# Where the gate units of the delta layer are made: before its scan, or inside the chunk loop

## The chip, the cores and the metric

The program runs on one core of one Trainium2 chip. A core has a matrix engine (TensorE, PE in the rows, with its weight loads as PEld), a vector engine (DVE), a scalar engine (ACT), GpSimd (POOL) and the queues that start transfers (SP for most of them). Each engine works through its own list of instructions in order, and waits on semaphores that other engines count up. The metric is the device time of one execution in microseconds (us), lower is better. The kernel before takes 531.47 us in the median of 3 runs (531.01 to 532.33).

## The reference, cut to what matters

The model has two blocks of cross attention, a recurrent layer and a feed forward part. The change lies in the recurrent layer of the second block, a gated delta rule over 16 heads of 64 channels, with a state S for each head. The batch is 2 and there are 128 tokens.

```python
def _L1_attn_ref(x, ...):                       # x: 2 x 128 x 128, normalised
    q = causal_dwconv_silu(x @ Wq.T, qcw, qcb)  # 1024 channels each
    k = causal_dwconv_silu(x @ Wk.T, kcw, kcb) * SCALE
    v = causal_dwconv_silu(x @ Wv.T, vcw, vcb)
    a = sigmoid(x @ Wa.T + ba)                  # decay of each value channel
    beta = sigmoid(x @ Wb.T + bb)
    def step(S, inp):
        err = einsum('bhij,bhj->bhi', S, kt) - vt
        S = at[..., None] * S - bt[..., None, None] * (err[..., None] * kt[:, :, None, :])
        return S, einsum('bhij,bhj->bhi', S, qt)
    o = scan(step, S0, (q, k, v, a, beta))
    o = (o - mean(o)) / sqrt(var(o) + EPS) * ln_w + ln_b
    g = sigmoid(x @ Wg.T)                       # the gate
    return (o * g) @ Wo.T
x = x + _L1_attn_ref(_layernorm(x), ...)
```

The gate is needed only after the scan. With N for the normalised o, the output is (N * ln_w * g) @ Wo.T + (ln_b * g) @ Wo.T. The kernel computes these two products apart: it calls ln_w * g `gatew` and ln_b * g `gateb`.

## The kernel before, in words

Everything is one launch, written engine by engine, and the order of each engine's instructions is the order of the source. Nothing is scheduled by a tool. The layer before is a cross attention that ends near 236 us of the span. The delta layer then has five stages.

**Units** (from 241 us). The 1024 channels are 8 blocks of 128. A unit is two blocks of products of the weights with the normalised tokens `XT` (L899, 128x256 outputs). A product of FP32 is one instruction in the program, and the trace records it as two. The order is the table `plan`: k and q of a block, then two blocks of a or of g (first a, then g), eight times over, then v in four units. Three banks (4, 5, 7) go round, so a unit's product waits until the unit three before has been read. For k, q and v ACT makes the first tap of the convolution (L1233), DVE adds three more (L1627, six instructions a unit), ACT takes the sigmoid (L1204) and POOL multiplies (L496, called silu here, 24 of them). POOL also makes the running products of the decay between its silus (L507 to L529). For g, ACT takes the sigmoid (L1216), DVE scales it into `gatew` (L1618), ACT scales it into `gateb` (L1223), a ring of two tiles, and PE multiplies that by Wo into bank 6 (L869, `add_gateb`). DVE adds bank 6 to X at the end of the stage (L1635).

**Gram** (`gram`, L882). For each block of k and q, PE makes their products with each other, of a chunk of 16 tokens at a time, when POOL has stored the block.

**Gram parts.** The products are cut in three BF16 parts, four quarters x = 0 to 3: ACT copies part 0 (L1244), DVE takes the rest (L1649, `gram_rest`), ACT copies part 1 (L1250), DVE takes part 2 (L1659).

**Turn and spread.** PE turns eight tiles at a time (L927, `turn_gram`, 16 groups), DVE and ACT take turns in copying them (L1666, L1254), PE spreads them over all lanes by a product with the 48x128 matrix `lanes` (L940, `spread_gram`), and DVE and ACT store the rows (L1684 and L1686, L1270 and L1271). Meanwhile POOL scales v by beta (L539), splits the decay of a chunk (L543 to L546) and fills `pre` (L547).

**Chunks and end.** DVE inverts the block diagonals (`invert`, from L287 on), and then chunks 0 to 7 follow. Inside a chunk DVE works row by row, and PE prepares the next state, turns k (`turn_k`, L957), waits for DVE's `a1_xd`, turns the scaled errors (L1015), and multiplies (L1025, L1037, L1047). After the last chunk come means and variances (L1062), the gate (L1839), the output product (L1069) and its addition to X (L1860).

`fill` (L704) issues products of the identity with itself (128x512) whose result nobody reads.

## Time and profile before

| | |
|---|---|
| median of 3 runs | 531.47 us (531.01 to 532.33) |
| the profiled execution | 534.42 us |
| its span, first to last instruction | 532.6 us |
| busy PE / DVE | 414.1 us (78%) / 411.3 us (77%) |
| busy ACT / POOL | 182.2 us (34%) / 169.5 us (32%) |
| mean granted clock of TensorE | 0.784 |
| chain that ended last | DVE 44%, PE 36%, issue 6%, ACT 5% |

Start times in the rows are microseconds from the first instruction. The granted clock is a share of full speed: 1.00 is 2.4 GHz, 0.50 is 1.2 GHz, and a value between is a stretch that holds both. In a timeline row the bracket says how long the engine was idle just before, and whose work ended that. A product waits at the position where it stands in PE's list, and everything behind it waits too.

### The profile page before, as it was taken

The page shows a single profiled execution, that of the slowest core. Times are in us where ns is not written, and L with a number is a line of the kernel's source. Part 1 is how long each engine was busy: PE and PEld are TensorE (multiplying, and loading weights), DVE is VectorE, ACT ScalarE, POOL GpSimd, SP SyncE. Part 2 cuts the span into 40 slices and gives each one's busy share as a digit, 9 for nine tenths or more (in the row PEclk, how much of TensorE's full clock was granted, in tenths as well). Part 3 has the DMA queues.
Part 4 walks back from the last instruction along what each step waited for, and adds up shares of the span by engine and source line. Part 5 has one row for each costly group of instructions (what it writes and reads, how often), then busy time and mean ns, then how long its engine had stood idle before and what let it go on. Part 6 is the DMA issues. An engine that isn't in the chain of part 4 may idle for free.

```text
span 532.6 us, 11963 instructions
## 1 busy us (share of the span) xinstructions
PE 414.1 (78%) x5031; PEld 255.9 (48%) x5031; DVE 411.3 (77%) x888; ACT 182.2 (34%) x351; POOL 169.5 (32%) x207
## 2 busy tenths in 40 slices
PE   4868999999987887897962891639887696959873
PEld 2623555555434433375751450526655464545651
DVE  5746899999158776436997459899899999999846
ACT  2501777777710111317964244121311203110101
POOL 4870030000000000002899626751573295052000
PEclk9968999999989998898995555555555755558988
DMA  6999930000090000000000000000000000000000
GB/s 229 285 273 257 209 102 2 1 3 2 9 386 3 1 1 1 0 1 0 4 3 1 0 2 0 2 1 1 2 1 3 2 2 1 2 2 0 1 0 10
DMA packets 8286, 24.09 MB, mean 45 GB/s; under 512 B 650, under 2 KB 2826, under 8 KB 7850
## 3 DMA queue, kind: packets, MB, share of 16 engines
q1 hardware_dynamic: 7386, 20.20, 12.3%
q10 hardware_dynamic: 848, 3.15, 2.5%
q8 instruction: 39, 0.64, 0.5%
q14 instruction: 13, 0.11, 0.1%
HBM read 16.53 MB, written 6.82 MB: 44 GB/s over the span
## 4 chain that ended last, share of the span: by engine, by line
DVE 44%; PE 36%; issue 6%; ACT 5%; DMA 4%; POOL 4%; SPq 0%; ACTq 0%; POOLq 0%; DVEq 0%
PE banks L690 6%; PE banks L676 6%; DMA k_parts_dram<-arena 4%; DVE arena L302 3%; PE banks L652 3%; DVE Qf L1720 3%; DVE wqk L1723 3%; DVE u1T L1705 3%; PE banks L927 2%; PE banks L838 2%; DVE arena L1727 2%; DVE arena L1627 1%; PE banks L940 1%; PE banks L853 1%; DVE attT L1706 1%
## 5 line engine op out<-in xcount | busy, mean ns | idle before, releaser
L1379 DVE TENSOR_REDUCE mx<-banks 128x2 f32<-128x1024 f32 x64 | 77.1, 1222 | 20.8 <-PE banks L652 19.8
L1147 ACT ACTIVATE PT<-banks 128x512 f32<-128x512 f32 x128 | 69.6, 595 | 44.0 <-PE banks L676 23.7
L704 PE MATMUL banks<-identb 128*128 128x512 bf16 x249 | 58.3, 387 | 0.0
L496 POOL TENSOR_TENSOR ctxT<-arena 128x256 f32<-128x256 f32 x16 | 11.6, 731 | 104.3 <-ACT arena L1204 103.6
L676 PE MATMUL banks<-Qst,arena 128*128 128x256 bf16 x256 | 40.4, 276 | 2.2 <-ACT PT L1147 1.9
L690 PE MATMUL banks<-PT,arena 128*32 128x128 f32 x1024 | 41.6, 280 | 0.1
L704 PEld LDWEIGHTS banks<-identb 128*128 128x128 bf16 x249 | 24.5, 100 | 28.0 <-issue 3.4
L1627 DVE SCALAR_TENSOR_TENSOR arena<-banks,wa1s,arena 128x254 f32<-128x254 f32 (+2 forms) x72 | 30.8, 474 | 3.6 <-ACT arena L1233 2.8
L690 PEld LDWEIGHTS banks<-PT,arena 128*32 128x32 f32 x1024 | 24.2, 110 | 14.8 <-issue 14.3
L652 PE MATMUL banks<-arena,Qst 64*128 64x512 bf16 x128 | 25.6, 397 | 4.5 <-DMA arena<-k_parts_dram 4.5
L1015 PE MATMUL banks<-cst,early 128*128 128x128 f32 x28 | 7.7, 432 | 27.2 <-DVE early L1714 27.2
L676 PEld LDWEIGHTS banks<-Qst,arena 128*128 128x128 bf16 x256 | 20.2, 99 | 17.5 <-issue 8.3
L974 PEld LDWEIGHTS banks<-work,arena 32*64 32x64 f32 x384 | 19.4, 205 | 14.1 <-issue 13.9
L1287 ACT ACTIVATE Qst<-banks 128x1024 f32<-128x1024 f32 x6 | 6.2, 1025 | 58.5 <-PE banks L983 58.5
L310 POOL TENSOR_TENSOR arena<-arena,att 128x1024 f32<-128x1024 f32 x4 | 8.1, 2036 | 54.5 <-DVE att L1706 54.5
L927 PE MATMUL banks<-identb,arena 128*48 128x128 bf16 x128 | 16.3, 312 | 11.7 <-ACT arena L1250 11.7
L1101 ACT ACTIVATE XT<-banks 128x256 f32<-128x256 f32 x6 | 2.3, 384 | 61.7 <-PE banks L617 61.7
L480 POOL MEMSET arena<- 128x1280 f32 x1 | 1.2, 1170 | 66.6 <-PE banks L690 66.6
L957 PE MATMUL banks<-cst,ctxT 128*64 128x128 f32 x48 | 12.3, 407 | 11.7 <-ACT arena L1278 7.7
L974 PE MATMUL banks<-work,arena 32*64 32x64 f32 x384 | 21.4, 297 | 0.0
L927 PEld LDWEIGHTS banks<-identb,arena 128*48 128x48 bf16 x128 | 12.8, 154 | 17.4 <-ACT arena L1250 11.8
L302 DVE TENSOR_TENSOR arena<-arena 128x768 f32<-128x768 f32 (+2 forms) x22 | 20.9, 1001 | 0.0
(376 smaller groups left out, 930.8 us busy)
## 6 DMA issues: line engine op xcount, KB each, us to landing
arena<-k_parts_dram ACTq DMA_DIRECT2D x3, 768.0 KB
arena<-k_parts_dram SPq DMA_DIRECT2D x3, 768.0 KB
ctxT<-ctxT_dram SPq DMA_DIRECT2D x4, 512.0 KB, 6.8
arena<-ctx_dram SPq DMA_DIRECT2D x1, 2048.0 KB, 7.6
arena<-w_a_dram SPq DMA_DIRECT2D x1, 2048.0 KB, 12.1
k_parts_dram<-arena SPq DMA_DIRECT2D x2, 768.0 KB, 4.6
k_parts_dram<-arena SPq DMA_DIRECT2D x3, 512.0 KB, 6.4
k_parts_dram<-arena SPq DMA_DIRECT2D x1, 1536.0 KB, 16.5
```

Of the source, the lines that this page charges most:

```text
L302: return eng.tensor_tensor(PQ[R].rearrange("p (b i) r s -> p b i r s", b=B), V[c % 2][R].rearrange("p (b i) s -> p b i s", b=B)[:, :, :, N ...
L652: i = pe.matmul(banks[:, 2 * (m % 2) + hh, :], Qst[half, pair, hh, b, :], Kst[half, pair, SK * b + 512 * c:SK * b + 512 * (c + 1)], start= ...
L676: m = pe.matmul(banks[:, 4 + n % 2, 256 * i:256 * (i + 1)], Kst[:, pair, SK * b + P * k:SK * b + P * (k + 1)], Qst[:, pair, :, b, :], star ...
L690: m = pe.matmul(banks[32 * j:32 * (j + 1), 6, 0:P], V0[:, v:v + 32], PT[:, n % 4, P * j:P * (j + 1)], start=(k == 0), stop=(k == KT - 1))
L704: pe.matmul(banks[:, bank, :].rearrange("p (n q) -> p n q", n=4), identb[:, :], identb[:, None, :].to_broadcast([P, 4, P]), start=True, st ...
L927: i = pe.transpose(half_banks[0:48, (4, 5, 0, 1)[g % 4], P * t:P * (t + 1)], Gp[:, 2 * b + c4, CH * n2 + 8 * half + t, :, :].rearrange("p ...
L974: i = pe.matmul(banks[64 * hp:64 * hp + 64, 4 + b, 64 * blk:64 * blk + 64], kN[rows, P * blk + 64 * hp:P * blk + 64 * hp + 64], DUt[rows, ...
L1147: act.activation(PT[:, n % 4, :], banks[:, 4 + n % 2, :], ACT.Exp).then_inc(s["probs"], 1)
L1379: dve.tensor_reduce(mx[:, m // 8, 2 * (m % 8):2 * (m % 8) + 2], banks[:, 2 * (m % 2):2 * (m % 2) + 2, :], AX_X, ALU.max).then_inc(s["max_r ...
L1627: i = dve.scalar_tensor_tensor(y[:, :, k:P], z[:, :, 0:P - k], cw[:, 4 * c8 + 3 - k:4 * c8 + 4 - k], y[:, :, k:P], ALU.mult, ALU.add)
L1705: link(dve.tensor_tensor(turned, T, y[:, :, None, :].to_broadcast([P, 16, 4, 4]), ALU.mult))
L1720: link(dve.tensor_tensor(Pr.rearrange("p (b i) r s -> p b i r s", b=B), split(V[c % 2][R])[:, :, :, None, :].to_broadcast([P, B, 8, 4, n]) ...
```

## The change

The g units leave `plan`, so their eight products, sigmoids and scalings leave the first stage. They are now made in the chunk loop: two in chunk 4, two in chunk 5 and four in chunk 6 (`GATES`), each as one product into the free half of bank 1, a sigmoid and two scalings, all three on ACT. A product waits for the sigmoid of the one before (`a1_gate`). `gateb` has a place for all eight blocks and its 16 products with Wo stand right ahead of the 16 of the output, which accumulate on top of them. DVE's addition L1635 is gone. Since `XT` must live longer, `inv2` moves to a free part of `early`.

ACT copies the four quarters of the Gram products ahead of its last two sigmoids. POOL makes seven of its decay products after the last silu and not between the silus, and waits for the four Gram parts (`a1_g3`) before it scales v. PE issues 46 unread products after the last Gram product, and 5 more ahead of the first spread.

```diff
+        gateb = kq[:, :, 0:4, :, :, :].rearrange("p i c b n t -> p i (c b n t)")
+        GATES = {4: range(0, 2), 5: range(2, 4), 6: range(4, 8)}
@@ gpsimd
-                if m == 13:
-                    plink(pool.tensor_copy(suf[:, :, 2], a1x[:, :, 3]))
...
             pool.wait_ge(s["a1_silu"], 24)
-            pool.wait_ge(s["a1_gateb"], 8)
-            pool.wait_ge(s["a1_gate"], 8)
-            pool.wait_ge(s["a1_gateb_used"], 8)
             plink(pool.memset(inv[0][:, :, :, :], 0.0))
             pool.memset(inv[0][:, :, :, 0:16:5], 1.0).then_inc(s["a1_blank"], 1)
+            plink(pool.tensor_copy(suf[:, :, 2], a1x[:, :, 3]))
+            plink(pool.tensor_tensor(suf[:, :, 1], a1x[:, :, 2], a1x[:, :, 3], ALU.mult))
+            plink(pool.tensor_tensor(suf[:, :, 0], a1x[:, :, 1], suf[:, :, 1], ALU.mult))
+            plink(pool.tensor_copy(pre[:, :, 4], cumx[:, :, 0, 4]))
+            for k in (1, 2, 3):
+                plink(pool.tensor_tensor(pre[:, :, 4 * k + 4], pre[:, :, 4 * k], cumx[:, :, k, 4], ALU.mult))
             pool.wait_ge(s["a1_beta"], 1)
+            pool.wait_ge(s["a1_g3"], 4)
@@ tensor
+            fill(46, 6)
...
             def spread_gram(g):
+                if g == 0:
+                    fill(5, 6)
                 pe.wait_ge(s[read[g % 2]], g // 2 + 1)
-                if g == 0:
-                    pe.wait_ge(s["x_ready"], 2)
...
                 turn_k(c, 1)
+                for i8 in GATES.get(c, ()):
+                    pe.wait_ge(s["a1_kn_in"], 3 * c + 1)
+                    if i8 >= 1:
+                        pe.wait_ge(s["a1_gate"], i8)
+                    pe.matmul(banks[:, 1, 256:512], wgo[:, P * i8:P * (i8 + 1)], XT[:, :], start=True, stop=True
+                              ).then_inc(s["a1_gpsum"], 1)
                 pe.wait_ge(s["a1_xd"], c + 1)
...
+            pe.wait_ge(s["a1_gateb"], 8)
+            pe.wait_ge(s["a1_skT_read"], NC - 1)
+            for b in range(B):
+                for i8 in range(8):
+                    pe.matmul(banks[:, 5 + b, 0:P], gateb[:, i8, P * b:P * (b + 1)],
+                              wgo[:, 1024 + P * i8:1024 + P * (i8 + 1)], start=(i8 == 0), stop=False)
             pe.wait_ge(s["a1_og"], 1)
@@ scalar
-            sigmoid(22)
-            sigmoid(23)
             for x in range(4):
                 ...                             # part 0 of the Gram products
+            sigmoid(22)
+            sigmoid(23)
...
                 copy_k(c, 1)
+                for i8 in GATES.get(c, ()):
+                    gate_t = gatew[:, :, i8, :]
+                    act.wait_ge(s["a1_gpsum"], i8 + 1)
+                    act.activation(gate_t, banks[:, 1, 256:512]..., ACT.Sigmoid).then_inc(s["a1_gate"], 1)
+                    act.wait_ge(s["a1_gate"], i8 + 1)
+                    act.activation(gateb[:, i8, :]..., gate_t, ACT.Copy, scale=...lnb...).then_inc(s["a1_gateb"], 1)
+                    act.wait_ge(s["a1_gateb"], i8 + 1)
+                    act.activation(gate_t, gate_t, ACT.Copy, scale=...lnw...).then_inc(s["a1_gatew"], 1)
                 act.wait_ge(s["a1_xdT"], c + 1)
@@ vector
-            dve.wait_ge(s["a1_gateb_used"], 8)
-            dve.tensor_tensor(X[:, :, :], X[:, :, :], banks[:, 6, 0:256]..., ALU.add).then_inc(s["x_ready"], 1)
...
+            dve.wait_ge(s["a1_gatew"], 8)
```

**PE, end of the units, before.** L899 are the last v products, L882 the Gram products, L927 the turns, L940 the first spread.

```order
L899 MATMUL banks<-XT,arena 128x256 [waits a1_conv,a1_lin]
L899 MATMUL banks<-XT,arena 128x256
L882 MATMUL banks<-ctxT 32x32 [waits a1_silu]
L882 MATMUL banks<-ctxT 32x32 x31
L927 MATMUL banks<-identb,arena 48x128 [waits a1_g3,a1_g2]
```

The same place of the changed kernel, whose lines L880, L863, L904 and L917 are those four, and L694 is `fill`.

```order
L880 MATMUL banks<-XT,arena 128x256 [waits a1_conv,a1_lin]
L880 MATMUL banks<-XT,arena 128x256
L863 MATMUL banks<-ctxT 32x32 [waits a1_silu]
L863 MATMUL banks<-ctxT 32x32 x31
L694 MATMUL banks<-identb 128x512 x46
L904 MATMUL banks<-identb,arena 48x128 [waits a1_g3,a1_g2]
L904 MATMUL banks<-identb,arena 48x128 x7
L904 MATMUL banks<-identb,arena 48x128 [waits a1_g3,a1_g2]
L904 MATMUL banks<-identb,arena 48x128 x7
L904 MATMUL banks<-identb,arena 48x128 [waits a1_g3,a1_g2]
L904 MATMUL banks<-identb,arena 48x128 x7
L694 MATMUL banks<-identb 128x512 x5
```

The turns now stand behind 46 products that nobody reads, and the first spread behind 5 more.

**POOL, from the last silu, before.** L496 are the silus, L536 and L537 blank `inv`, L539 scales v.

```order
L496 TENSOR_TENSOR arena<-arena 128x8x2x16 [waits a1_sig] x3
L536 MEMSET arena 128x2048 [waits a1_gate,a1_gateb_used,a1_gateb,a1_silu]
L537 MEMSET arena 128x128x4 [waits pool_steps]
L539 TENSOR_TENSOR arena<-arena 128x2048 [waits a1_beta]
L543 CAST early<-arena 128x16x8
```

The changed kernel there: L498 are the silus, L521 to L526 the seven decay products, L529 scales v.

```order
L498 TENSOR_TENSOR arena<-arena 128x8x2x16 [waits a1_sig] x8
L519 MEMSET arena 128x2048 [waits a1_silu]
L520 MEMSET arena 128x128x4 [waits pool_steps]
L521 COPY arena<-arena 128x512
L522 TENSOR_TENSOR arena<-arena 128x512 [waits pool_steps]
L523 TENSOR_TENSOR arena<-arena 128x512 [waits pool_steps]
L524 COPY arena<-arena 128x128 [waits pool_steps]
L526 TENSOR_TENSOR arena<-arena 128x128 [waits pool_steps] x3
L529 TENSOR_TENSOR arena<-arena 128x2048 [waits a1_g3,a1_beta,pool_steps]
L533 CAST early<-arena 128x16x8
```

The silus stand together, and the scaling of v has moved behind seven instructions and the wait for the Gram parts.

**PE in chunk 6, before.** L974 and L983 end the new state, L995 are products of k with the next chunk, L1015 turns the errors.

```order
L995 MATMUL banks<-ctxT 32x32 [waits a1_kn_in]
L995 MATMUL banks<-ctxT 32x32 x31
L1015 MATMUL banks<-cst,early 128x128 [waits a1_abc_in,a1_xd]
L1015 MATMUL banks<-cst,early 128x128 x3
```

The changed kernel there (L972 and L998 are those two, L992 is the gate's product).

```order
L972 MATMUL banks<-ctxT 32x32 [waits a1_kn_in]
L972 MATMUL banks<-ctxT 32x32 x31
L992 MATMUL banks<-XT,PT 128x256 [waits a1_gate,a1_kn_in] x4
L998 MATMUL banks<-cst,early 128x128 [waits a1_abc_in,a1_xd]
L998 MATMUL banks<-cst,early 128x128 x3
```

Four products, each with a wait on ACT, stand ahead of the turn of the errors.

## Rows read from the trace of the kernel before

**Rows 1.** The page's second part, granted clock in 40 slices of the span.
```profile
PEclk9968999999989998898995555555555755558988
```
**Rows 2.** The chain of waits, 290 to 317 us (start, length, what).
```profile
290.26 4.60 issue
...
295.32 0.47 PE banks L940
...
314.92 0.98 PE banks L940 x2
...
316.77 1.66 DVE arena L287
```
**Rows 3.** Groups by line and form, DVE, 243 to 290 us (busy us, mean ns).
```profile
L1618 DVE TENSOR_SCALAR arena<-arena,wa1s 128x256 f32<-128x256 f32 x8 | 5.1, 682 | 0.0
```
**Rows 4.** Timeline of the units, 252 to 273 us (start, length, what).
```profile
252.90 1.97 PE L899 MATMUL banks<-XT,arena 128*128 128x256 f32 x8 [0.19 <-DVE arena L1627]
...
255.96 2.68 DVE L1627 SCALAR_TENSOR_TENSOR arena<-banks,wa1s,arena 128x254 f32<-128x254 f32 x6 [0.16 <-ACT arena L1233]
...
259.97 0.73 POOL L496 TENSOR_TENSOR ctxT<-arena 128x256 f32<-128x256 f32 x1 [1.42 <-ACT arena L1204]
...
271.66 0.73 POOL L496 TENSOR_TENSOR ctxT<-arena 128x256 f32<-128x256 f32 x1
...
272.44 0.76 PE L882 MATMUL banks<-ctxT 64*32 64x32 f32 x64 [0.33 <-POOL ctxT L496]
```
**Rows 5.** Windows: stretch, length, busy PE, PEld, DVE, ACT, POOL, granted clock, DMA.
```profile
288.70:291.50 2.80, 2.73 (x24) 2.50 (x24) 2.60 (x3) 1.22 (x2) 2.80 (x2) 0.50 0.00 0
291.50:295.30 3.80, 0.00 (x0) 0.00 (x0) 3.80 (x3) 0.00 (x0) 3.80 (x2) 0.92 0.00 0
295.30:316.00 20.70, 20.68 (x120) 11.82 (x120) 7.27 (x32) 7.77 (x31) 5.91 (x5) 0.50 0.00 1
```
**Rows 6.** Timeline of DVE and POOL, 281 to 298 us.
```profile
281.97 0.41 DVE L1635 TENSOR_TENSOR X<-X,banks 128x256 f32<-128x256 f32 x1
...
289.35 0.68 DVE L1659 TENSOR_TENSOR arena<-arena 128x512 bf16<-128x512 f32 x1
289.43 4.95 POOL L539 TENSOR_TENSOR arena<-arena 128x2048 f32<-128x2048 f32 x1
...
290.19 4.74 DVE L1659 TENSOR_TENSOR arena<-arena 128x512 bf16<-128x512 f32 x1 [0.17 <-ACT arena L1250]
...
297.71 3.72 POOL L547 TENSOR_TENSOR arena<-arena 128x1536 f32<-128x1536 f32 x1
```
**Rows 7.** Groups by line and form, POOL, 243 to 303 us.
```profile
L521 POOL TENSOR_TENSOR arena<-arena 128x512 f32<-128x512 f32 x1 | 2.2, 2153 | 0.0
```
**Rows 8.** Timeline of the last stretch of fills behind the chunks.
```profile
484.10 8.37 PE L704 MATMUL banks<-identb 128*128 128x512 bf16 x38
```
**Rows 9.** Timeline at the turn of the errors, chunks 4, 5 and 6.
```profile
423.24 1.12 PE L1015 MATMUL banks<-cst,early 128*128 128x128 f32 x4 [3.42 <-DVE early L1714]
...
447.06 1.11 PE L1015 MATMUL banks<-cst,early 128*128 128x128 f32 x4 [2.47 <-DVE early L1714]
...
464.92 0.65 ACT L1290 ACTIVATE arena<-banks 64x256 f32<-64x256 f32 x2
...
467.80 1.11 PE L1015 MATMUL banks<-cst,early 128*128 128x128 f32 x4 [2.95 <-DVE early L1714]
```
**Rows 10.** Groups by line and form, ACT, 243 to 290 us.
```profile
L1223 ACT ACTIVATE arena<-arena,wa1s 128x256 f32<-128x256 f32 x8 | 3.6, 501 | 0.1
...
L1216 ACT ACTIVATE arena<-banks 128x256 f32<-128x256 f32 x8 | 2.7, 381 | 1.6 <-PE banks L899 1.6
```
**Rows 11.** Timeline of the output products, and of L869 in the first stage.
```profile
269.32 1.05 PE L869 MATMUL banks<-PT,arena 128*128 128x128 f32 x8
...
504.56 2.32 PE L704 MATMUL banks<-identb 128*128 128x512 bf16 x10
...
509.26 5.47 PE L1069 MATMUL banks<-PT,arena 128*128 128x128 f32 x32 [2.37 <-DVE arena L1839]
```

More of the change, by code:

```diff
@@ L224, in perceiver_kernel @@
         inv1, inv2 = (a.rearrange("p (x n) -> p x n", n=2)
-                      for a in (XN[:, :, :].rearrange("p b t -> p (b t)"), XT[:, :]))
+                      for a in (XN[:, :, :].rearrange("p b t -> p (b t)"), early[:, 1920:2176]))
         inv3, inv4 = q1T[:, 0:P], q1T[:, P:2 * P]
@@ L255, in perceiver_kernel @@
         for i in range(8):
-            units += [[("k", i), ("q", i)], [("ag"[i // 4], 2 * (i % 4)), ("ag"[i // 4], 2 * (i % 4) + 1)]]
+            units += [[("k", i), ("q", i)]]
+            if i < 4:
+                units += [[("a", 2 * i), ("a", 2 * i + 1)]]
         for i in range(0, 8, 2):
@@ L863, in _ @@
             pe.wait_ge(s["in_wa1"], 32)
-            def add_gateb(k):
-                pe.wait_ge(s["a1_gateb"], k + 1)
-                for b in range(B):
-                    m = pe.matmul(banks[:, 6, P * b:P * (b + 1)], gateb[:, k % 2, P * b:P * (b + 1)],
-                                  wgo[:, 1024 + P * k:1024 + P * (k + 1)], start=(k == 0 and b == 0),
-                                  stop=(k == 7 and b == 1))
-                m.then_inc(s["a1_gateb_used"], 1)
             def gram(blk):
@@ L896, in _ @@
                 for name, i in unit:
[L897 removed]
+                    w = wa1s[:, WA1S["b"]] if name == "b" else \
                         wa1[:, 1024 * "qkva".index(name) + P * i:1024 * "qkva".index(name) + P * (i + 1)]
@@ L903, in _ @@
                     gram(i - 3)
-                if name == "g" and i >= 2:
-                    add_gateb(i - 2)
-                    add_gateb(i - 1)
                 if name == "v" and i == 0:
-                    add_gateb(6)
-                    add_gateb(7)
                     gram(5)
@@ L1068, in _ @@
                 for i8 in range(8):
-                    i = pe.matmul(banks[:, 5, P * b:P * (b + 1)], O1[:, b, i8, :],
-                                  wgo[:, 1024 + P * i8:1024 + P * (i8 + 1)], start=(i8 == 0), stop=(i8 == 7))
+                    i = pe.matmul(banks[:, 5 + b, 0:P], O1[:, b, i8, :],
+                                  wgo[:, 1024 + P * i8:1024 + P * (i8 + 1)], start=False, stop=(i8 == 7))
             i.then_inc(s["a1_y"], 1)
@@ L1859, in _ @@
             Xf = X[:, :, :].rearrange("p b d -> p (b d)")
-            link(dve.tensor_tensor(Xf, Xf, banks[:, 5, 0:256], ALU.add))
+            link(dve.tensor_tensor(X[:, :, :], X[:, :, :], banks[:, 5:7, 0:P], ALU.add))
             layer_norm(X, XN, s["xn_ready"])
```

41 lines of the change are left out of this document (7 added, 34 removed).

## Prediction, written before the changed kernel was run

> **What bounds the kernel now.** I read the granted clock first [rows 1]. It stands at half speed in nearly all slices from the middle of the span to slice 36, that is from about 280 us on. Then the chain of waits: between the end of the units and the first chunk it passes through a stretch of 4.60 us given as "issue", and then through PE's turns and spreads from 295.32 to 315.90 [rows 2]. The windows say what that stretch is: PE is busy for 20.68 of 20.70 us at a clock of 0.50, while DVE and ACT have 7.3 and 7.8 us of work in it [rows 5]. So it is bound by PE, and PE runs at half speed. The "issue" of 4.60 us is explained by the timeline: the last L1659, which takes 0.68 us elsewhere, takes 4.74 us, and POOL's scaling of v (L539, 4.95 us) runs over the same time [rows 6]. Both read two operands from SBUF. I read this as DVE held up by POOL. Inside the chunks DVE's row work is the chain, and PE waits 2.5 to 3.4 us for it at the turn of the errors [rows 9].
>
> The sum below is made in the profiled execution (534.42 us, span 532.6). It is 2.95 us above the median of 531.47. I take the difference worked out here off both.
>
> **Units.** DVE loses eight L1618, 5.1 us [rows 3]. That much doesn't come off, because POOL is behind it. The silus from the ninth on (start 259.97) run with a decay product between each pair and no gap, up to the 14th, which ends at 272.39. The Gram product behind it waits for that [rows 4], and two v units are queued behind that Gram product on PE. The changed kernel keeps the decay products up to this silu. It starts the ninth about 1.3 us earlier, since ACT's four gate instructions and PE's two no longer stand ahead of its sigmoid, and the 14th ends near 271.1. From there: the Gram product 0.8 to 1.1 us, two products at 0.5 us warm [rows 4] or 1.0 us at the halved clock, ACT's two taps 1.0, two units of DVE at 2.67 each [rows 4]. That gives 279.2 to 280.6. I take 280.1, for 282.4 now, the end of L1635 [rows 6]: a gain of 2.3 us here. I lean to the slow end because PE now has gaps near 3 us while it waits for POOL, and the clock may fall in them.
>
> **Gram parts.** Now this takes from 282.4 to 294.9 [rows 6]. The changed kernel makes part 0 ahead of the last sigmoids, so DVE starts its rests at once (two L1649, 1.3 us), waits for two sigmoids and one L1250 on ACT, and then runs four L1659 at 0.68 and two rests at 0.69 in alternation with ACT: about 5.9 us, done at 286.0. POOL's scaling waits for it, so the 4.06 us above the plain 0.68 are gone. POOL now runs two other reads of two operands in that time, near 2 us at the most [rows 7]. One collision could cost that much.
>
> **What is late next is PE.** Its last Gram product ends near 276.0. Then come 46 fills at 0.22 us each (8.37 us for 38) [rows 8], 10.1 us, to 286.1. 24 turns took 2.73 us at half speed [rows 5], 1.4 to 2.7, and five fills 1.1. The first spread starts near 289.3, instead of 295.32: 6.0 us earlier. The fills, and not the parts, set this start.
>
> **Turns and spreads.** The term that decides. 20.6 us for 16 groups are 1.29 us a group now. At the full clock the lower end is half of it, 0.64. What hangs on the weight loads does not all halve, and DVE and ACT need at least 7.3 and 7.8 us together with their hand-overs, so I take 0.80 a group, 12.8 us. The upper end is the present 20.6. With 12.8 the last spread is at 302.1, and DVE could begin `invert` at 303.0, after the same 0.87 us as now [rows 2].
>
> Does the clock stay up? The 24 first turns, behind a long idle time of PE, ran at 0.50. After them it was up (0.92 mean of the next 3.8 us), though PE did nothing in these [rows 5]. It then dropped, and the dense mix of turns and spreads did not bring it back in 20 us [rows 5]. So turns count as work for the clock, and the mix was not enough to raise it from the lower level. In the changed kernel it need only hold the upper level, straight behind 46 dense fills. In other stretches of this trace the upper level outlasted gaps. I expect it to hold.
>
> The Trainium skill ("TensorE: Matmul & The Clock Gate", Part 4: PE-mode transpose) says against this that the full clock does not engage for transposes, as they do not count as busy. By that rule two thirds of this mix would be nothing, and the clock would fall soon after the fills. The first half of the trace's evidence disagrees with it (a rise behind 24 turns alone), the second half agrees.
>
> **POOL as the new neighbour.** After the last silu (near 282.1) it has 2.8 us of blanks, the seven decay products (2.15 us for the dearest [rows 7], the other six between 0.4 and 1.2, some 6.9 in all), v at 4.3 to 4.95, and from L543 to the end of L547 7.06 us (294.38 to 301.43) [rows 6]. That ends at 303.4. DVE's `invert` reads two operands from SBUF, so L547 would hold it to 303.4 instead of 303.0. Start of `invert` 303.4 instead of 316.77: **the gain up to the chunks is 13.4 us.**
>
> The Trainium skill ("SBUF — State Buffer", the notes under the port diagram) calls this an exclusive lock between a DVE instruction with two SBUF inputs and a GpSimd one that reads SBUF. L1659 at 4.74 us agrees. If no such lock held at `invert`, the sum would be 0.4 us better.
>
> **The chunks.** A gate costs one product (0.49 us at the full clock, 8 records in 1.97 us for four products [rows 4]; 0.98 at the half clock) and on ACT 0.38 + 0.50 + 0.50 us [rows 10]. The next product waits for the sigmoid, so a gate takes the larger of 0.98 + 0.1 + 0.38 = 1.46 and ACT's 1.38 and some hand-over: 1.45 us either way. The path is PE's turn of the errors. Behind it on PE stand L1025 and L1037, on ACT the copy of the errors, and DVE waits for the same turn.
> - Chunk 4: n gates delay PE by (n - 1) x 1.45 + 0.98 = 2.4 us for two. PE idles 3.42 there [rows 9]. Nothing.
> - Chunk 5: 2.4 against 2.47 of idle time. Nothing, at the most 0.3 by ACT.
> - Chunk 6: four gates, 3 x 1.45 + 1.0 = 5.35 us, and they start only when ACT has copied L1290, at 465.6. They end at 470.9, the turn started at 467.80 [rows 9]. **A loss of 3.1 us**, all of it on DVE's path. Bounds: 0 if the four fit, 5 if each hand-over costs half a microsecond more.
>
> **The end.** The fills end at 506.88. The 16 new products are 32 records, at 1.05 us for 8 [rows 11] 4.2 us, to 511.1. The output products start at 509.26 now. They took 5.47 us with a part of it at the half clock. Warm they take 4.2, so they end at 515.3 instead of 514.73: a loss of 0.6 us, between 0 and 2.7 (the whole delay with the clock still down, and the half-clock price).
>
> **Sum.** 13.4 - 3.1 - 0.6 = 9.7 us. 534.42 becomes 524.7 for a profiled execution, 531.47 becomes **521.8 us**.
>
> **Rivals.**
> - *The clock falls in the spread.* The rule above and the 20 us at 0.50 speak for it, the rise behind 24 turns against. The first spread stays at 289.3, the turns and spreads take 20.6, `invert` starts at 310.8, gain 6.0. Less 3.7: 2.3 us, 529.2 us.
> - *The unread products run at the half clock and push the turns back.* This is the slower side. 46 fills at twice 0.22 are 20.2 us, from 276.0 to 296.2. 24 turns at half speed end at 298.9, the five fills at 301.1, later than 295.32 by 5.8. The spread then takes its 20.6. With the 3.7 of chunks and end: 9.5 slower, 541.0 us. Even with a clock that comes up after a third of the fills the start is lost, not the spread. It decides from about 30 cold fills on. Against it: fills brought the clock back within some 3 us wherever they stand in the trace.
> - *Less in the way than I think.* 0.70 us a group, the units at 279.2 and PE with them, no collision at `invert`: 1.6 + 0.9 + 0.4 = 2.9 us better, if POOL, too, is done by then. POOL ends only 0.9 us earlier, so I count 519.
> - That the gates do not leave the path at all would be the sum without the first term (2.3), which the fills' start hides anyway: the same 521.8. So the removed gate work alone is worth almost nothing, because PE's fills end when they end.
>
> **Chances.** Forecast 0.62, less in the way 0.11, clock falls 0.20, cold fills 0.07. A difference of 0.3% (1.6 us) is about what a measurement of this kernel can tell from no change. Faster by more: the first two and most of the third, 0.87. Within: 0.06. Slower: 0.07. The range of the likeliest case alone is 519 to 525 (0.70 to 0.95 us a group, the gates of chunk 6 between 2 and 5). To hold eight in ten it has to take in most of the third: 517 to 529.5.
>
> **What would show it.** Right: a granted clock near 1.00 in the stretch of turns and spreads, and a pair of groups in about 1.6 us there. L1659 at about 0.7 us four times. DVE's first row of `invert` held by POOL's L547 (L537 in the changed kernel). An idle time of DVE near 3 us more in chunk 6 that PE's turn ends, and none in chunk 5. Wrong: a clock of 0.50 in the spread (529), `invert` later than 305, chunk 4 or 5 longer than now, or a first spread later than 292.

## The result

| | before | changed | ratio |
|---|---|---|---|
| median, run side by side | 531.90 us (4 runs, 531.01 to 532.78) | 521.00 us (4 runs: 515.70, 519.88, 522.12, 525.43) | 0.9755, 95% interval 0.9718 to 0.9793 |
| the same kernel measured again | 532.79 us | 523.28 us (6 runs, 519.65 to 526.91) | 0.9808, 0.9759 to 0.9857 |
| profiled execution | 534.42 us, span 532.6 | 515.70 us, span 513.9 | |
| mean granted clock | 0.784 | 0.84 | |

The changed kernel is 1.9 to 2.5% faster, for 1.8% predicted (521.8 us). Here and below, the ratios leave out executions over 1.5% above the fastest of their kernel (here 525.43), and the medians leave out none. The executions of the changed kernel lie 10 us apart, and the profiled one was the shortest, so its profile has to be read with that in mind.

The granted clock first, part 2 of the changed kernel's page. It answers to [rows 1].

```profile
PEclk9969999999999997999869965557566575768998
```

Counted from 0, half speed began in slice 21 before and lasted to slice 35 with one break. Now slices 21 and 22 (269.8 to 295.5 us) are at the upper level. They hold the unread products, the first turns and most of the spread. The windows of that stretch answer to [rows 5] (columns as there).

```profile
276.00:281.90 5.90, 5.90 (x28) 2.55 (x26) 5.30 (x10) 3.02 (x6) 5.51 (x5) 1.00 0.00 0
281.90:284.60 2.70, 2.70 (x30) 1.76 (x29) 1.56 (x3) 0.59 (x1) 2.54 (x3) 1.00 0.00 0
284.60:297.20 12.60, 12.39 (x121) 7.38 (x120) 6.90 (x33) 7.22 (x32) 12.00 (x11) 1.00 0.01 2
```

The same 16 groups take 12.6 us at 1.00, for 20.7 us at 0.50. PE's timeline of the changed kernel shows how it comes there, with no idle time from the last Gram product (L863) on: fills (L694), 24 turns (L904), five fills, first spread (L917).

```profile
271.25 0.76 PE L863 MATMUL banks<-ctxT 64*32 64x32 f32 x64
271.93 10.10 PE L694 MATMUL banks<-identb 128*128 128x512 bf16 x46
281.97 1.52 PE L904 MATMUL banks<-identb,arena 128*48 128x128 bf16 x24
283.42 1.25 PE L694 MATMUL banks<-identb 128*128 128x512 bf16 x5
284.60 0.39 PE L917 MATMUL banks<-arena,lanes 48*128 48x512 bf16 x1
```

DVE's and POOL's timeline of the changed kernel answers to [rows 6]. L1639 is the last Gram part (L1659 before), L537 the filling of `pre` (L547 before), L289 the first row of `invert` (L287), L1685 the first row of chunk 0.

```profile
280.43 0.68 DVE L1639 TENSOR_TENSOR arena<-arena 128x512 bf16<-128x512 f32 x1
281.28 1.34 DVE L1639 TENSOR_TENSOR arena<-arena 128x512 bf16<-128x512 f32 x1 [0.17 <-ACT arena L1226]
...
295.97 3.72 POOL L537 TENSOR_TENSOR arena<-arena 128x1536 f32<-128x1536 f32 x1
...
297.49 2.39 DVE L289 COPY arena<-arena 128x192 f32<-128x192 f32 x1
...
304.97 0.43 DVE L1685 TENSOR_TENSOR u1T<-arena 128x256 f32<-128x256 f32 x1
```

The last part takes 1.34 us, not 4.74. DVE's first row of `invert` takes 2.39 us and ends 0.19 us after POOL's L537 (299.69). POOL is the new neighbour on the path.

**Where the time is.** I measure from the last turn of x into `XT` ahead of the delta layer (PE, 240.05 in the kernel before), to the start of chunk 0, to the turn of the errors of chunk 6, to the turn of X behind the layer. "Again" is the profiled execution (522.79 us) of the second measurement of the changed kernel.

| us | before | changed | changed, again |
|---|---|---|---|
| start to the turn of x | 240.05 | 235.98 | 237.04 |
| to chunk 0 | 82.67 | 68.99 | 69.24 |
| to the errors of chunk 6 | 145.08 | 144.91 | 150.09 |
| to the turn of X | 50.65 | 49.85 | 50.45 |

Ahead of the turn of x no instruction differs. Over the fourteen traces of this study, all of kernels alike in this stretch, it comes between 235.98 and 241.22: 5 us of difference that belong to no change. Without the head start in it the gain is 14.7 us in the first trace of the changed kernel and 8.6 us in the second. Of the 6.0 us between the two, 5.2 lie in the chunks.

### The profile page after: what moved, and what is told of

It is laid out like the page before. It is cut to its first block, busy times and chain, and to the rows that moved or that the text cites. A ratio compares the mean times of both kernels' runs of the same rounds, so it can differ in the third digit from the quotient of the medians.

```text
span 513.9 us, 12052 instructions
## 1 busy us (share of the span) xinstructions
PE 401.6 (78%) x5080; PEld 244.2 (48%) x5082; DVE 404.4 (79%) x879; ACT 186.5 (36%) x359; POOL 169.2 (33%) x207
## 3 DMA queue, kind: packets, MB, share of 16 engines
q1 hardware_dynamic: 7386, 20.20, 12.8%
## 4 chain that ended last, share of the span: by engine, by line
DVE 43%; PE 41%; issue 5%; ACT 4%; DMA 4%; POOL 3%; SPq 0%; ACTq 0%; POOLq 0%
PE banks L680 7%; PE banks L666 6%; PE banks L694 5%; DMA k_parts_dram<-arena 4%; DVE arena L304 3%; DVE Qf L1700 3%; PE banks L642 3%; DVE wqk L1703 3%; DVE u1T L1685 3%; DVE arena L1707 2%; PE banks L904 2%; DVE arena L1610 2%; PE banks L880 2%; PE banks L843 1%; PE banks L828 1%
## 5 line engine op out<-in xcount | busy, mean ns | idle before, releaser
L694 PE MATMUL banks<-identb 128*128 128x512 bf16 x300 | 70.4, 389 | 0.0
L694 PEld LDWEIGHTS banks<-identb 128*128 128x128 bf16 x300 | 29.5, 101 | 34.3 <-issue 4.3
L498 POOL TENSOR_TENSOR ctxT<-arena 128x256 f32<-128x256 f32 x16 | 11.5, 729 | 100.0 <-ACT arena L1193 99.4
L998 PE MATMUL banks<-cst,early 128*128 128x128 f32 x28 | 7.7, 431 | 31.3 <-DVE early L1694 31.3
L880 PE MATMUL banks<-XT,arena 128*128 128x256 f32 x64 | 20.4, 468 | 2.9 <-DVE arena L1610 2.9
L998 PEld LDWEIGHTS banks<-cst,early 128*128 128x128 f32 x28 | 5.1, 216 | 34.9 <-DVE early L1694 34.9
L934 PE MATMUL banks<-cst,ctxT 128*64 128x128 f32 x48 | 11.0, 374 | 12.3 <-ACT arena L1254 7.7
L1030 PE MATMUL banks<-cst,arena 64*64 64x64 f32 x224 | 15.3, 325 | 5.6 <-ACT arena L1293 5.6
L1700 DVE TENSOR_TENSOR Qf<-arena 128x256 f32<-128x256 f32 (+2 forms) x24 | 19.1, 794 | 0.8
## 6 DMA issues: line engine op xcount, KB each, us to landing
arena<-w_a_dram SPq DMA_DIRECT2D x1, 2048.0 KB, 13.6
```

The lines of the kernel that those rows point to most:

```text
L694: pe.matmul(banks[:, bank, :].rearrange("p (n q) -> p n q", n=4), identb[:, :], identb[:, None, :].to_broadcast([P, 4, P]), start=True, st ...
L880: pe.matmul(product(n), w, XT[:, :], start=True, stop=True).then_inc(s["a1_psum"], 1)
L1700: link(dve.tensor_tensor(Pr.rearrange("p (b i) r s -> p b i r s", b=B), split(V[c % 2][R])[:, :, :, None, :].to_broadcast([P, B, 8, 4, n]) ...
```

## The experiments

Each was run beside the kernel before (532.8 to 533.9 us), in 5 to 12 executions. "Stretch" is the time from the turn of x to chunk 0, "chunks" that from the errors of chunk 0 to those of chunk 6, in the profiled execution.

| kernel | median us | ratio, 95% interval | profiled us | stretch | chunks |
|---|---|---|---|---|---|
| before | 532.8 to 533.9 | | 534.42 | 82.67 | 132.30 |
| changed, again | 523.28 | 0.9759 to 0.9857 | 522.79 | 69.24 | 137.34 |
| gates_stay | 518.29 | 0.9686 to 0.9766 | 521.02 | 70.78 | 132.24 |
| order_only | 526.32 | 0.9811 to 0.9900 | 532.25 | 77.52 | 132.25 |
| fills_only | 526.89 | 0.9842 to 0.9940 | 528.85 | 77.04 | 132.41 |
| no_fills | 524.13 | 0.9789 to 0.9888 | 524.39 | 70.16 | 137.78 |
| v_first | 530.66 | 0.9823 to 0.9950 | 523.43 | 70.26 | 137.99 |
| v_first_no_fills | 531.32 | 0.9923 to 0.9985 | 531.62 | 78.22 | 137.97 |
| gates_all_6 | 528.79 | 0.9846 to 0.9948 | 528.70 | 69.94 | 142.87 |
| gates_early | 520.21 | 0.9693 to 0.9785 | 522.09 | 69.05 | 133.03 |
| gates_two | 518.81 | 0.9690 to 0.9743 | 519.41 | 70.08 | 132.15 |
| fills_34 | 524.56 | 0.9775 to 0.9846 | 519.68 | 69.10 | 132.16 |
| decay_between | 519.01 | 0.9698 to 0.9775 | 523.25 | 68.94 | 132.70 |

**The changed kernel again**, without an edit.

> The changed kernel once more, to see how far its times and its trace repeat. The profiled execution of it took 515.7 us against a median of 521.0 of four, with a spread of 9.7 us where the kernel before had under 2. Theory 1 (clock phase): the 3.1 us that four gates cost in chunk 6 depend on whether PE came early to it at the full clock; in the profiled execution it did and they cost 0.14 us. Then a second trace shows another chunk in which the clock was up, the turn of the errors of chunk 6 ends 3 to 4 us later wherever the clock was down there, and executions lie between 515 and 523. Theory 2 (the spread is in the turn and spread stage, which holds the full clock in some executions and not in others): then this stage takes 12.5 us in one trace and up to 20 in another, and the times show two groups about 6 to 8 us apart.

Measured: 523.28 us. Its spread ran at 1.00 as in the first trace, but chunks 4 and 6 took 23.77 and 24.24 us, for 20.82 and 20.88 there. That is what the first theory expects. What follows is in the account of chunk 4 below.

**gates_stay**: the kernel before, with the new order of ACT and POOL, the wait and the unread products, but the gates left where they were.

```diff
 # kernel before, and:
+            plink(pool.tensor_copy(suf[:, :, 2], a1x[:, :, 3]))   # all seven, behind the silus
...
+            pool.wait_ge(s["a1_g3"], 4)
+            fill(46, 4)                        # behind the last Gram product
+                    fill(5, 6)                 # ahead of the first spread
-            sigmoid(22)                        # ACT: now behind the Gram copies
-            sigmoid(23)
```

> The kernel before with all of the change but the move of the gate units: ACT's and POOL's order, the wait for the Gram parts, and the 46 (in bank 4, behind the twentieth convolution) and 5 unread products. My theory: the fills set the start of the turns, and the gates on DVE and PE are worth next to nothing; the fills start about 5 us later than in the changed kernel (277 against 272 with the same start of the units), so it loses those 5 us and wins back what the gates cost later (0 to 3): 521 to 526 us. Rival: the gates were the main thing, and this is within 2 us of the kernel before, 530 us.

Measured: 518.29 us, 5.0 us below the changed kernel. So all of the gain, and more, comes from the other part of the change. Moving the gates shortens the stretch by 1.5 us (70.78 to 69.24) and costs 5.1 in the chunks.

**order_only** and **fills_only** take gates_stay apart: the first without the 51 unread products, the second without the new order and the wait.

> The kernel before, with nothing but the new order on ACT (part 0 of the Gram products ahead of the last two sigmoids) and on POOL (seven decay products behind the silus, scaling of v behind the Gram parts). No unread products, gates in the first stage. Theory (the collision made the gap): L1659 takes 0.7 us, the first spread follows the turns with no gap, the clock that the turns bring up holds, and the stage takes 12.6 us in most executions: 519 to 524. Rival (the fills are needed): the stage takes 20.6 us and the kernel is 4 to 5 us faster than before, 527 to 528.

> The kernel before with nothing but the unread products added: 46 behind the last Gram product, five ahead of the first spread (behind its wait for X). The order of ACT and POOL is that of before, so POOL's scaling of v still stands beside DVE's last Gram part, and the turns can't start before about 289 (groups 0 to 3) and the spread not before 295. Theory (the clock holds only if no gap opens between the unread products and the turns, and the order closes that gap): the unread products end near 287 to 289, the turns start near 290, the five products and the parts leave PE idle for 3 to 4 us, as in v_first; the clock of the spread is up in some executions only. Median 526 to 532, in the profiled execution either a spread of 12.5 us (then near 524) or of 21 us (near 532). Rival (the unread products alone carry the gain, the order nothing but the shift of 4 us): the clock is up in every execution, the spread takes 12.5 to 13 us, median 522 to 524, which with order_only at 526.3 and gates_stay at 518.3 would make the two parts add up.

Measured: 526.32 and 526.89 us. Each alone brings 6.6 to 7.0 us, 13.6 in sum, and both bring 14.5. So in the medians they nearly add up, as the rival for fills_only had it, but at a time 3 us above the 522 to 524 that it named. The time itself lies in the range of my theory, that the clock is up in some executions only. Five of the six lie between 526.45 and 528.85 and one at 534.15, which speaks for a clock that is up in nearly all, but only one was profiled. That trace shows that the upper level can outlast a gap. The windows (columns as above) are the 46 fills, the gap in which DVE's part and POOL's v collide, the five fills, and the spread.

```profile
277.00:287.00 10.00, 10.00 (x46) 4.30 (x45) 7.39 (x17) 5.83 (x13) 9.55 (x14) 1.00 0.01 2
290.30:295.20 4.90, 0.00 (x0) 0.00 (x0) 4.90 (x3) 0.24 (x1) 4.90 (x2) 1.00 0.00 0
295.30:297.30 2.00, 2.00 (x5) 0.54 (x5) 0.26 (x1) 0.00 (x0) 1.78 (x4) 0.54 0.00 0
297.40:310.60 13.20, 13.01 (x121) 7.69 (x120) 6.88 (x33) 7.18 (x32) 4.02 (x2) 0.94 0.00 1
```

PE does nothing for 4.9 us and keeps 1.00. The level falls behind the gap, and comes back within the first group of the spread, which takes 13.2 us. In order_only the gap between the turns and the spread is 0.58 us, and the level is low all the same. Its windows are the last units, the idle time, the 24 turns and the spread.

```profile
276.00:282.00 6.00, 1.38 (x68) 0.91 (x66) 5.82 (x15) 4.26 (x11) 3.68 (x6) 0.79 0.01 3
282.00:287.80 5.80, 0.00 (x0) 0.02 (x1) 5.33 (x11) 3.50 (x8) 4.46 (x6) 0.50 0.00 1
287.80:291.10 3.30, 2.73 (x24) 2.48 (x24) 3.27 (x5) 1.22 (x2) 3.14 (x3) 0.50 0.00 0
291.10:312.30 21.20, 21.13 (x120) 11.82 (x120) 7.62 (x34) 7.79 (x32) 14.87 (x11) 0.50 0.00 1
```

This execution (532.25) was by far the longest of its kernel; the other five took 523.1 to 526.7 us. Whether their spread was fast can't be told from the time. A fast one is 8.6 us shorter, but this trace also came late to the turn of x (241.15, for 235.98 at the earliest) and took the longest of all fourteen behind the chunks (52.36 us to the turn of X, for 48.75 at the least). These two alone make 8.8 us.

**no_fills**: the changed kernel without the 46 and the five.

```diff
-            fill(46, 6)
-                if g == 0:
-                    fill(5, 6)
```

> The changed kernel without the 46 and the 5 unread products. Clock theory: the turns may start 2 to 3 us earlier, but the stage of turns and spreads runs at 1.2 GHz and takes 20.6 us instead of 12.6, so the kernel is 5 to 6 us slower than the changed one: near 526. Rival (order theory: the gain comes from the shorter stage of units and parts, and the clock would have been up anyway, since PE is idle for less time now): the stage takes about 12.6 us and the kernel is 2 us faster than the changed one, near 518.

Measured: 524.13 us, and two of the six executions took 529.2 and 531.5. In the profiled one (524.39) the 24 turns, behind 7.58 us of idle time, run at 0.54, and the spread is at the upper level from its first group on. Its windows (idle time, turns, spread):

```profile
276.00:283.60 7.60, 0.11 (x10) 0.00 (x0) 7.12 (x16) 5.59 (x12) 5.21 (x7) 0.72 0.00 0
283.60:286.80 3.20, 2.73 (x24) 2.50 (x24) 2.96 (x5) 1.22 (x3) 3.12 (x3) 0.54 0.02 5
286.80:299.40 12.60, 12.38 (x120) 7.38 (x120) 7.18 (x34) 7.20 (x31) 11.92 (x11) 1.00 0.01 2
```

The same 24 turns, the same work behind them, and the other level than in order_only. So without the fills the level of the spread is a matter of the execution: it was up in this one of the four traces without them. With them it was 1.00 or 0.94 over the spread in all ten. The time is neither the 526 of my theory nor the 518 of the rival, and it shows what the profiles alone would hide: in the changed kernel the fills are worth 0.9 us in the median, which is not clear of the noise, but gates_stay has them and is 8.0 us below order_only. Why they are worth so much less in one kernel than in the other is open.

**v_first**: POOL scales v right behind its blanks and doesn't wait for the Gram parts, so that DVE's last part meets it again. **v_first_no_fills** drops the fills too.

```diff
+            pool.wait_ge(s["a1_beta"], 1)
+            pool.tensor_tensor(vb[:, :, :, :], vb..., nb..., ALU.mult).then_inc(s["a1_vb"], 1)
             plink(pool.tensor_copy(suf[:, :, 2], a1x[:, :, 3]))
...
-            pool.wait_ge(s["a1_beta"], 1)
-            pool.wait_ge(s["a1_g3"], 4)
-            pool.tensor_tensor(vb[:, :, :, :], vb..., nb..., ALU.mult).then_inc(s["a1_vb"], 1)
```

> The changed kernel, but POOL scales v right behind its blanks, ahead of the seven decay products and without the wait for the Gram parts, as the kernel before had it. Port theory: the scaling (4.5 us) falls on the last one or two L1639 of DVE, which take 4 to 5 us instead of 0.7, the last part is done 2 to 4 us later, and since the fills hide only about the first 0.5 us of that, the first spread is late by 2 to 3: the kernel is 2 to 3 us slower than the changed one, near 523. Rival: PE's fills and turns hide it, no difference.

> Both the scaling of v right behind the blanks (no wait for the Gram parts) and no unread products. Theory (the collision made the gap in which the clock fell): the last L1639 is held by about 4 us, PE idles 3 to 4 us behind the first 24 turns, the clock falls, and the stage of turns and spreads takes 20.6 us: 8 us above the one without fills alone, 532. Rival (the clock falls or not by chance, and without fills it is the same with and without the collision): 524 to 526.

Measured: 530.66 and 531.32 us, for 523 and 532 expected. The collision is back in both. In v_first_no_fills the row reads as follows (DVE's timeline), and PE has a gap of 3.84 us behind the turns. In v_first the five fills stand in that gap, and 1.51 us of it are left.

```profile
282.64 0.68 DVE L1635 TENSOR_TENSOR arena<-arena 128x512 bf16<-128x512 f32 x1
283.50 4.74 DVE L1635 TENSOR_TENSOR arena<-arena 128x512 bf16<-128x512 f32 x1 [0.17 <-ACT arena L1222]
```

In v_first_no_fills the spread took 21.1 us at 0.50, and the stretch is 78.22. In v_first the profiled execution had its spread at 1.00 and took 523.43 us; the others took 528.5 to 532.7. In fills_only the same collision did no such harm, although the gap was longer. I can't tell from these traces why, as none of the long executions of v_first was profiled. It stays open.

**gates_all_6**: all eight gates in chunk 6.

```diff
-        GATES = {4: range(0, 2), 5: range(2, 4), 6: range(4, 8)}
+        GATES = {6: range(0, 8)}
```

> The changed kernel with all eight gates in chunk 6. Price theory: a gate in a chunk without slack costs its round trip of 1.75 us (product, sigmoid and hand-overs at 1.2 GHz), so chunk 6 grows by 7.0 us over the changed kernel's, and chunks 4 and 5 lose nothing: with 2 to 3 us back from chunk 4 the kernel is 4 to 5 us slower than the changed one, 527 to 528. Rival (each chunk that holds gates pays a fixed price for the detour, not one per gate): faster than the changed kernel by the 2.5 us of chunk 4, 520 to 521.

Measured: 528.79 us. Chunk 6 (errors of chunk 5 to those of 6) took 31.36 us, for 20.74 without gates and 24.24 with four: 7.1 us for four more, 1.78 each. PE's timeline of this kernel (L992 a gate's product, L998 the turn of the errors) shows that each waits for ACT's sigmoid, L1279, of which one row of ACT follows:

```profile
448.97 1.22 PE L992 MATMUL banks<-XT,PT 128*128 128x256 f32 x2 [0.77 <-ACT arena L1266]
450.75 1.19 PE L992 MATMUL banks<-XT,PT 128*128 128x256 f32 x2 [0.56 <-ACT arena L1279]
...
461.29 1.19 PE L992 MATMUL banks<-XT,PT 128*128 128x256 f32 x2 [0.56 <-ACT arena L1279]
462.28 1.06 PE L998 MATMUL banks<-cst,early 128*128 128x128 f32 x4
```

```profile
451.98 0.38 ACT L1279 ACTIVATE arena<-banks 128x256 f32<-128x256 f32 x1 [0.29 <-PE banks L992]
```

1.19 us and 0.56 of waiting are 1.75 us for a gate at half speed, where I had taken 1.45. The sigmoid is 0.38 of the wait and the hand-overs are 0.18, for which I had put 0.1. The product takes 1.19 to its end, for which I had put 0.98.

**gates_early** and **gates_two**: products and sigmoids in the first chunks, where PE waits long for DVE, the scalings as before in chunks 4 to 6.

```diff
-        GATES = {4: range(0, 2), 5: range(2, 4), 6: range(4, 8)}
+        GATES = {0: range(0, 4), 1: range(4, 7), 2: range(7, 8)}   # gates_two: {0: range(0, 5), 1: range(5, 8)}
+        SCALES = {4: range(0, 3), 5: range(3, 6), 6: range(6, 8)}
```

> The changed kernel with the products and sigmoids of the eight gates in chunks 0, 1 and 2 (four, three, one), where PE idles 9.9 and 6.5 us and some in chunk 2 before the turn of the errors; the two scalings stay on ACT in chunks 4 to 6 (three, three, two), behind which PE does not wait. Gate theory: the changed kernel pays about 5 us for gates in chunks 4 and 6 (2.9 and 3.5 us in the second trace), and this one pays at most 1 of it, in chunk 2. So 4 to 5 us less than the changed kernel: 518 us, or a little below, and the seven turns of errors stand at the distances of the kernel before. Rival (the changed kernel's later chunks are longer because the clock differs in them by chance, and not by the gates): no difference to the changed kernel, 523.

> As gates_early (products and sigmoids of the gates early, scalings in chunks 4, 5 and 6), with five gates in chunk 0 and three in chunk 1, none in chunk 2. Theory: chunk 0 and 1 have PE idle while DVE's rows run, enough for 5 x 1.75 = 8.7 us and 5.2 us; chunk 2 falls back from 22.57 to 20.7 to 21.2 us. Distance from the first to the seventh turn of errors 132.2 to 132.8 us (gates_early 133.0, changed kernel again 137.3). Median 518 to 520.5 (gates_early 520.2). Rival: chunk 0 or 1 has no more room, one of them grows by 1 to 3 us, median 521 to 523.

Measured: 520.21 and 518.81 us, chunks 133.03 and 132.15 us. In gates_two nothing of the gates is left in the loop's time: PE still waits 3.83 us for the errors of chunk 0 behind five gates, and 2.20 in chunk 1 behind three. It, gates_stay and decay_between below are the fastest versions I found, level with one another.

**fills_34**: 34 unread products for the 46.

> The changed kernel with 34 unread products in the place of 46. The step tested: that these products, and not the Gram parts, set the start of the first turns. By it the turns start when the 34 are done, 12 x 0.22 = 2.6 us earlier or as soon as the parts are there (in the kernel after, the parts 0 and 1 of the first two quarters were there about 1 us ahead of the turns), so the spread starts 0.5 to 1 us earlier, and the median is 522 to 523 (changed kernel again: 523.3), if the clock is up as before. Rival: the 34 leave the clock less certain to be up, a median of 524 to 527 with executions near 530.

Measured: 524.56 us, not different from the changed kernel again. It lies in the rival's range, but no execution came near 530. PE did come earlier, by 1.6 us (first spread 47.0 us after the turn of x, for 48.6), but chunk 0 did not. The rows of fills_34, DVE and POOL:

```profile
299.72 4.12 DVE L289 COPY arena<-arena 128x192 f32<-128x192 f32 x1
299.75 3.90 POOL L537 TENSOR_TENSOR arena<-arena 128x1536 f32<-128x1536 f32 x1
...
308.93 0.42 DVE L1685 TENSOR_TENSOR u1T<-arena 128x256 f32<-128x256 f32 x1
```

DVE's copy takes 4.12 us, for 2.39 in the changed kernel, and ends as POOL ends. Chunk 0 starts 5.28 us after the end of POOL's L537 here, 5.28 in the changed kernel, 5.29 in its second trace, 5.31 in no_fills. So POOL sets the start of the chunks, not PE, as long as the spread is fast. A part of the 5.28 us is its next instruction, which blanks `inv`: it starts as L537 ends (299.74, 1.88 us, in the changed kernel) and holds DVE's second copy (300.25, 1.56 us).

**decay_between** tests this: gates_two with POOL's seven decay products back between the silus.

```diff
+                if m == 13:
+                    plink(pool.tensor_copy(suf[:, :, 2], a1x[:, :, 3]))
...                                             # and so on to m == 19
-            plink(pool.tensor_copy(suf[:, :, 2], a1x[:, :, 3]))
...
```

> gates_two (518.8) with POOL's seven decay products back between its silus 14 to 20, as they stood in the kernel before. Compared are stretches of the profiled executions. Theory (with the spread at the upper clock, POOL's end at L537 sets the start of the chunks; in fills_34, where PE was 1.6 us earlier, DVE's first row of invert took 4.12 us instead of 2.39 and chunk 0 came no earlier): POOL has the seven (7.6 us) behind it when the silus end, but its silus 14 to 24 come later by that much, less the 3.9 us (1.64 + 1.06 + 1.22) for which it now waits between them. The last silus and the Gram products behind them come 3 to 6 us later, and with them the unread products and the turns; POOL ends its chain 2 to 4 us earlier against PE, and DVE's first row of invert is back to 1.1 to 1.7 us. Net: the start of chunk 0, measured from the last turn of x ahead of the delta layer (70.1 us in gates_two), 68 to 72, a median of 517 to 521. Rival (POOL does not bind, PE does): the whole delay of 3 to 6 us arrives at chunk 0, the median is 522 to 525.

Measured: 519.01 us (gates_two: 518.81), the stretch 68.94 us (70.08). POOL's L546 ends at 301.76, ahead of DVE's `invert` at 304.10. So that instruction is off the path there, and the stretch is 1.1 us shorter. POOL is not quite off it: the first copy still takes 1.77 us, beside POOL's blank of `inv` (303.87, 1.80 us). The 1.1 us are not seen in the median. The delay of PE by 3 to 6 us that I expected didn't come: the first spread is at 49.99 us from the turn of x, for 50.01.

## Why the prediction came out right, and where it was wrong

All stretches are set against the trace of before; the changed kernel's first trace is moved by the 4.07 us that it was ahead at the turn of x.

**Units, parts and fills: right.** Predicted 280.1 for the end of the units, 276.0 and 286.1 for the fills, 289.3 for the first spread. Measured, moved: DVE's first rest of a Gram part starts at 280.2, the fills run from 276.0 to 286.1, the first spread is at 288.67.

**The clock holds, 0.80 a group: right.** From the first spread to the end of the last the 16 groups take 12.54 us at 1.00, 0.78 a group, for 12.8 predicted and 20.99 before. It is 0.60 of the time and not half; the weight loads in it went from 11.82 to 7.38 us. The rule of the Trainium skill that I weighed ("TensorE: Matmul & The Clock Gate", Part 4: PE-mode transpose), that the full clock does not engage for transposes, is contradicted in that form: the mix with two thirds turns kept 1.00 for 12.6 us, and in no_fills the level was 1.00 right behind 24 turns and nothing else. It is borne out so far that the mix did not raise the level in the 21 us of v_first_no_fills and order_only.

**POOL at `invert`: right in the wait, not in its reason.** Predicted that L547 holds it to 303.4. Measured, moved: 303.76. The reason given was that `invert` reads two operands from SBUF. The row that is held, L289, is a copy and reads one. What I had as a detail of 0.4 us turned out, in fills_34, to be the bound of the whole stretch. "The fills, and not the parts, set this start" is true of PE, and nothing hangs on it.

**Gain up to the chunks: 13.4 us predicted.** 13.68 and 13.43 measured (82.67 less 68.99 and 69.24).

**Chunks: this step failed.** I wrote "Chunk 4: n gates delay PE by (n - 1) x 1.45 + 0.98 = 2.4 us for two. PE idles 3.42 there [rows 9]. Nothing." and forecast a loss of 3.1 us in chunk 6 alone. The second trace shows 5.04 us. The 3.42 us were no slack that the kernel has. They were there because the clock was up ahead of that turn in the one trace I read. The windows of the kernel before and of fills_only, which has no gates in the loop either, over the same part of chunk 4, from 12.24 to 5.24 us ahead of the turn:

```profile
411.00:418.00 7.00, 6.04 (x140) 3.46 (x138) 6.49 (x19) 1.56 (x3) 0.00 (x0) 0.96 0.01 4
```

```profile
405.60:412.60 7.00, 7.00 (x70) 4.25 (x70) 6.45 (x19) 0.00 (x0) 0.00 (x0) 0.50 0.01 4
```

At 0.96 PE gets 140 recorded products done in these 7 us, at 0.50 the first 70 of them. In fills_only PE then comes to the turn of chunk 4's errors with no idle time at all (PE's timeline):

```profile
416.99 1.06 PE L960 MATMUL banks<-cst,ctxT 128*64 128x128 f32 x4 [0.68 <-ACT arena L1281]
417.84 1.06 PE L1018 MATMUL banks<-cst,early 128*128 128x128 f32 x4
```

The same is so in gates_stay and order_only, and in all eleven traces with half speed in this part. Only in the three with the upper level there does PE wait: 3.42 us before, and 0.58 and 0.64 behind two gates in the first trace of the changed kernel and in fills_34. The chunk is hardly longer without the idle time (20.82 to 21.15 us), so the path does not show that its slack is gone. Two gates then delay it by their full length. PE's timeline of the changed kernel, again, and DVE's row for which the turn would have had to wait:

```profile
406.24 1.06 PE L934 MATMUL banks<-cst,ctxT 128*64 128x128 f32 x4 [0.68 <-ACT arena L1254]
407.10 1.06 PE L992 MATMUL banks<-XT,PT 128*128 128x256 f32 x2
408.72 1.19 PE L992 MATMUL banks<-XT,PT 128*128 128x256 f32 x2 [0.56 <-ACT arena L1279]
409.71 1.06 PE L998 MATMUL banks<-cst,early 128*128 128x128 f32 x4
```

```profile
406.49 0.23 DVE L1694 TENSOR_TENSOR early<-att,arena 128x64 f32<-128x64 f32 x1
```

The errors are ready at 406.72 and the turn starts at 409.71. Chunk 4 grows by 2.95 us (20.82 to 23.77); chunks 4 and 5 together by 1.55, as chunk 5 gives half of it back. Chunk 6 grows by 3.50. Both are 5.05. Where the clock was up in these chunks, the loss was gone: in the changed kernel's first trace and in fills_34 the chunks took 132.16 us, and these were the executions of 515.70 and 519.68. The four traces with two gates in chunk 4, four in chunk 6 and no upper level ahead of them (again, no_fills, v_first, v_first_no_fills) are at 137.3 to 138.0. So the gates cost nothing or 5 us, by the level of the clock at two places. That this is half of why the executions lie 10 us apart is not shown, as two of ten were profiled; the other scatter seen in the traces is 5 us ahead of the turn of x and 3.6 behind the chunks.

**A gate at 1.45 us: too small**, 1.75 at half speed. In chunk 6 this made 3.50 us of loss, for 3.1 predicted.

**The end: 0.6 us of loss predicted, 0.8 and 0.2 of gain measured.** The 16 new products took 3.73 us and the 16 of the output 3.74, for 4.2 each in the sum and 5.47 before [rows 11]: the clock stayed up through both. PE's timeline of the changed kernel:

```profile
486.53 2.32 PE L694 MATMUL banks<-identb 128*128 128x512 bf16 x10
488.69 3.73 PE L1053 MATMUL banks<-PT,ctxT 128*128 128x128 f32 x32
492.26 3.74 PE L1058 MATMUL banks<-PT,arena 128*128 128x128 f32 x32
```

**"The removed gate work alone is worth almost nothing": right in its direction.** It is worth 1.5 us ahead of the chunks and costs 5.1 in them.

**The sum.** 9.7 us predicted. The second trace, without the head start, has 8.6: 13.4 for 13.4, -5.0 for -3.1, +0.2 for -0.6. The medians are 10.9 and 9.5 apart. The number came out well because the largest term was right and a loss that was 2 us too small fell within the scatter.

**The rivals.** That the clock falls in the spread (529.2) is seen in traces, but only without the fills. Cold fills (541.0) were seen in none. What I held against them, that fills bring the clock back within some 3 us wherever they stand, the trace of before does not show: the fills from 148.16 on ran at the lower level until 152.1 (mean 0.57 from 148.20 to 152.10), and at 484.10 the level was up before they began.

## What to carry to other kernels

Idle time of an engine is slack only at the clock at which it was read. Where the granted clock changes between executions, look for the same place in a trace, or in a neighbouring turn of the loop, at the lower level before you put work there. Place moved work where the wait is longest (here chunks 0 and 1, 9.88 and 6.55 us of idle time in the kernel before), not where it just fits. And take a bundled change apart: here one half was worth 14.5 us and the other lost 5 of them.

## What the runs showed of the hardware that I had not expected

- The upper level of PE's clock outlasted 4.9 us without any product (fills_only, window 290.30 to 295.20, 1.00), while the dense mix of turns and spreads did not raise the lower one in 20.7 us (before, rows 5), nor in 21.1 (v_first_no_fills and order_only, 0.50). Holding and raising are two things.
- A plain copy on DVE is held by POOL too, not only an operation with two inputs, and by a memset as well. Each of the two copies of `invert` (L289, 128x192, SBUF to SBUF) ends 0.19 or 0.20 us after an instruction of POOL that ran beside it, in all fourteen traces, and took between 0.67 and 4.12 us. In v_first the first ends behind L536 (0.67 us) and the second behind a memset (1.55 us). How long a copy takes that nothing holds, no trace here shows. The two-input L290 beside the same memset took 0.40, so it wasn't held. The Trainium skill ("SBUF — State Buffer", the warning on DVE blocking DMA) says that an fp32 copy from SBUF to SBUF runs in a mode that takes both ports. The rows agree.

The rows of v_first, DVE and then POOL:

```profile
302.20 0.67 DVE L289 COPY arena<-arena 128x192 f32<-128x192 f32 x1
302.77 0.40 DVE L290 TENSOR_TENSOR XN<-arena 128x128 f32<-128x128 f32 x1
...
303.25 1.55 DVE L289 COPY arena<-arena 128x192 f32<-128x192 f32 x1
```

```profile
298.94 3.73 POOL L536 TENSOR_TENSOR arena<-arena 128x1536 f32<-128x1536 f32 x1
302.73 1.88 POOL L556 MEMSET arena<- 128x2048 f32 x1
```
